# Third stage of a decoder kernel: two VectorE operations instead of three for the quantized rows, an fp32 transpose, the rounding constant taken off in the PSUM copy

## The diff under test

Before, DVE computes round(x * inv) + MAGIC, then takes MAGIC off and cuts at 127, then cuts at -127 and writes bf16, which PE transposes into a bf16 view of PSUM. After, DVE multiplies and cuts at 127, then cuts at -127 and adds MAGIC, which rounds, and the fp32 result, still with MAGIC in it, is transposed as fp32. ACT's copy out of PSUM then adds -MAGIC as a bias and writes bf16. One more constant, a 128 x 1 tile with -MAGIC, is set by POOL at the start, and four waits count 6 constants instead of 5. The tile `qxi` and the semaphore `round` are gone.

```diff
--- before.py
+++ after.py
@@ -45,6 +45,7 @@
         rhsT_sb, ident_sb, posT_sb = sb("rhsT", [D, D]), sb("ident", [D, D]), sb("posT", [D, NPOS])
         ident_bf, causal_sb = sb("ident_bf", [D, D], bf16), sb("causal", [S, HG * SK], bf16)
         kmask_sb, vmask_sb = sb("kmask", [D, HG]), sb("vmask", [SK, G * D])
+        mmagic = sb("mmagic", [S, 1])
         mhalf, half, eps2 = sb("mhalf", [S, 1]), sb("half", [S, 2]), sb("eps2", [S, 2])
         warm = sb("warm", [S, 1])
         mean_w = sb("mean_w", [D, D])
@@ -79,7 +80,7 @@
         hsq = sb("hsq", [S, DFF])
         uo, xb = ring("uo", [S, D]), ring("xb", [S, D])
         xf = ring("xf", [S, D])
-        qx, qxi = ring("qx", [S, D]), ring("qxi", [S, D], bf16)
+        qx = ring("qx", [S, D])
         qxT = ring("qxT", [D, S], bf16)
         fin = ring("fin", [S, D])
         tiny = ring("tiny", [S, 4])
@@ -183,7 +184,7 @@
             "qu0", "cap", "xn_kept", "fden", "kT0", "y_ps", "u", "ostats", "content", "added2", "added3", "added1",
             "xn", "y_half")}
         F1 = {n: sem("f1_" + n) for n in (
-            "stats", "var", "rstd", "xn", "amax", "scale", "inv", "round", "clip", "q", "qT_ps", "qT", "acc_ps",
+            "stats", "var", "rstd", "xn", "amax", "scale", "inv", "clip", "q", "qT_ps", "qT", "acc_ps",
             "deq", "deq2", "out", "stored0", "stored1")}
 
         block = ctx.enter_context(nc.Block())
@@ -294,11 +295,12 @@
         @block.gpsimd
         def _(pool):
             pool.memset(mhalf[:, :], -0.5).then_inc(consts, 1)
+            pool.memset(mmagic[:, :], -MAGIC).then_inc(consts, 1)
             pool.memset(half[:, :], 0.5).then_inc(consts, 1)
             pool.memset(eps2[:, 0:1], 0.0).then_inc(consts, 1)
             pool.memset(eps2[:, 1:2], 1e-5).then_inc(consts, 1)
             pool.memset(mean_w[:, :], 0.5 / (D * DFF)).then_inc(consts, 1)
-            pool.wait_ge(consts, 5)
+            pool.wait_ge(consts, 6)
 
             pool.memset(vmask_sb[:, :], 0.0).then_inc(vmask_set, 1)
             pool.wait_ge(vmask_set, 1)
@@ -429,7 +431,7 @@
             act.dma_start(wk0_sb[:, :], wk0T).then_inc(attn0_loaded, 16)
             for dst, src in ((kmask_sb, kmask), (causal_sb, causal)):
                 act.dma_start(dst[:, :], src).then_inc(masks_loaded, 16)
-            act.wait_ge(consts, 5)
+            act.wait_ge(consts, 6)
             load_table(ACT.Exp)
 
             def attn0(s, par):
@@ -545,7 +547,7 @@
                 t, p = s - 7, 1 - par
                 if on(t):
                     act.wait_ge(F1["qT_ps"], t + 1)
-                    act.activation(qxT[p][:, :], PS[:, 5, 256:256 + S // 2].bitcast(bf16), ACT.Copy).then_inc(F1["qT"], 1)
+                    act.activation(qxT[p][:, :], PS[:, 5, 256:256 + S], ACT.Identity, bias=mmagic[:, :], scale=1.0).then_inc(F1["qT"], 1)
                 t, p = s - 3, 1 - par
                 if on(t):
                     exp_heads(prob[p], nmax[p], ssum[p], 10, 2).then_inc(A1["probs"], 1)
@@ -661,7 +663,7 @@
                     dve.tensor_scalar(ve[p][:, 0:1], mv[p][:, 1:2], 1e-5, None, ALU.add).then_inc(sems["var"], 1)
 
             dve.wait_ge(first_loaded, 32)
-            dve.wait_ge(consts, 5)
+            dve.wait_ge(consts, 6)
             sv = [0]
 
             def link(ins):
@@ -904,11 +906,9 @@
                 t, p = s - 6, par
                 if on(t):
                     dve.wait_ge(F1["inv"], t + 1)
-                    dve.tensor_scalar(qx[p][:, :], xf[p][:, :], tiny[p][:, 1:2], MAGIC, ALU.mult, ALU.add).then_inc(F1["round"], 1)
-                    dve.wait_ge(F1["round"], t + 1)
-                    dve.tensor_scalar(xf[p][:, :], qx[p][:, :], MAGIC, 127.0, ALU.subtract, ALU.min).then_inc(F1["clip"], 1)
+                    dve.tensor_scalar(xf[p][:, :], xf[p][:, :], tiny[p][:, 1:2], 127.0, ALU.mult, ALU.min).then_inc(F1["clip"], 1)
                     dve.wait_ge(F1["clip"], t + 1)
-                    dve.tensor_scalar(qxi[p][:, :], xf[p][:, :], -127.0, None, ALU.max).then_inc(F1["q"], 1)
+                    dve.tensor_scalar(qx[p][:, :], xf[p][:, :], -127.0, MAGIC, ALU.max, ALU.add).then_inc(F1["q"], 1)
                 t, p = s - 1, 1 - par
                 if on(t):
                     dve.wait_ge(A1["hk_ps"], 2 * t + 2)
@@ -1007,7 +1007,7 @@
                 for _ in range(n):
                     mm(PS[:, 3, 0:D], mean_w[:, :], mean_w[:, :])
 
-            pe.wait_ge(consts, 5)
+            pe.wait_ge(consts, 6)
             constant_products(10)
             pe.wait_ge(first_loaded, 32)
 
@@ -1230,7 +1230,7 @@
                 if on(t):
                     pe.wait_ge(F1["q"], t + 1)
                     freed(pe, (A1["added2"], t + 6, t + 5), (A1["probT0"], t + 4, t + 3), (F1["qT"], t, t - 1))
-                    pe.transpose(PS[:, 5, 256:256 + S // 2].bitcast(bf16), qxi[p][:, :], ident_bf[:, :]).then_inc(F1["qT_ps"], 1)
+                    pe.transpose(PS[:, 5, 256:256 + S], qx[p][:, :], ident_sb[:, :]).then_inc(F1["qT_ps"], 1)
                 t, p = s - 4, par
                 if on(t):
                     pe.wait_ge(A1["probT2"], t + 1)
```

## What the kernel has to compute

```python
def _L1_ffn_ref(lhs, rhs):                      # lhs = layernorm(x)
    lhs_scale = max(|lhs| over a row, 1e-12) / 127
    rhs_scale = max(|rhs| over a column, 1e-12) / 127
    q_lhs = clip(round(lhs / lhs_scale), -127, 127).astype(int8)
    q_rhs = clip(round(rhs / rhs_scale), -127, 127).astype(int8)
    acc = dot(q_lhs, q_rhs)                     # int32
    return acc.astype(float32) * lhs_scale * rhs_scale
x = x + _L1_xattn_ref(layernorm(x), ctx_1024, ctx_1024, mask, ...)
x = x + _L1_ffn_ref(layernorm(x), L1_ffn_rhs)
```

## Baseline

| what | us |
|---|---|
| median of 3 runs (lowest, highest) | 449.82 (449.65, 452.0) |
| profiled execution: span | 447.1 |
| PE busy | 412.8 (92%) |
| PE weight load busy | 313.4 (70%) |
| DVE busy | 380.6 (85%) |
| ACT busy | 377.9 (85%) |
| POOL busy | 252.8 (57%) |
| mean granted PE clock | 0.977 of full speed |

### Profiler output for the unedited kernel

The page is one execution under the profiler, slowest core; times in us unless marked ns, Lnnn a source line. Parts: engine busy times, 40 slices in busy tenths (PEclk is TensorE's granted clock), DMA queues, the critical chain, the costliest instruction groups (busy, mean ns, idle before and its releaser), DMA issues.

```text
span 447.1 us, 16738 instructions
## 1 busy us (share of the span) xinstructions
PE 412.8 (92%) x6147; PEld 313.4 (70%) x6147; DVE 380.6 (85%) x1236; ACT 377.9 (85%) x1483; POOL 252.8 (57%) x370
## 2 busy tenths in 40 slices
PE   8999999998789998999999999999999999998771
PEld 6555565654457677877788888877888887887560
DVE  5799999989758984697779999998999999899954
ACT  1999999998945565599999999999999999999851
POOL 4388888887967651023345454644745555365765
PEclk9999999999979999999999999999999999999796
DMA  7250000000000002999667667666757847772000
GB/s 215 60 195 25 15 7 11 11 8 15 2 0 2 0 2 74 241 215 217 141 146 172 151 144 171 150 131 153 167 134 152 192 118 164 153 171 53 6 8 23
DMA packets 54392, 44.88 MB, mean 100 GB/s; under 512 B 43952, under 2 KB 49328, under 8 KB 54320
## 3 DMA queue, kind: packets, MB, share of 16 engines
q1 hardware_dynamic: 53616, 43.59, 41.1%
q10 hardware_dynamic: 704, 0.32, 0.3%
HBM read 22.92 MB, written 20.97 MB: 98 GB/s over the span
## 4 chain that ended last, share of the span: by engine, by line
PE 71%; DVE 17%; ACT 5%; issue 3%; POOL 2%; DMA 1%; SPq 1%; POOLq 0%; ACTq 0%; DVEq 0%
PE PS L1003 61%; PE PS L1213 4%; PE PS L1019 3%; PE PS L1179 1%; DMA wr<-in_wr 1%; DVE relr L753 1%; ACT prob L523 1%; DVE nmax L705 1%; DVE nmax L707 1%; POOL prob L320 1%; DVE relw L748 1%; DVE nmax L676 1%; DVE probT L683 1%; PE PS L1169 1%; DVE nmax L770 1%
## 5 line engine op out<-in xcount | busy, mean ns | idle before, releaser
L377 POOL TENSOR_TENSOR prob<-prob,rsum 128x480 f32<-128x480 f32 x64 | 66.4, 1057 | 83.1 <-DVE rsum L903 59.7
L523 ACT ACTIVATE prob<-prob,nmax 128x120 f32<-128x120 f32 x256 | 100.2, 417 | 1.8 <-DVE nmax L923 1.8
L439 ACT ACTIVATE prob<-PS,nmax 128x120 f32<-128x120 f32 x256 | 89.6, 393 | 4.2 <-DVE nmax L770 2.5
L320 POOL TENSOR_TENSOR prob<-prob,rsum 128x480 f32<-128x480 f32 x64 | 62.5, 988 | 22.8 <-DVE rsum L743 12.7
L439 ACT ACTIVATION_READ_ACCUMULATOR prob<-PS,nmax 128x1 f32 x256 | 61.2, 239 | 0.0
L523 ACT ACTIVATION_READ_ACCUMULATOR prob<-prob,nmax 128x1 f32 x256 | 56.8, 222 | 0.0
L1003 PE MATMUL PS<-xnT,wq 128*128 128x128 f32 x288 | 43.1, 286 | 2.2 <-ACT xnT L591 1.1
L1003 PE MATMUL PS<-rT,qv 64*32 64x152 f32 x2048 | 40.7, 292 | 2.5 <-issue 2.2
L1003 PE MATMUL PS<-probT,hv 120*64 120x128 f32 x512 | 36.0, 284 | 6.8 <-ACT probT L608 4.4
L1003 PE MATMUL PS<-ctx,wk 128*128 128x120 f32 x288 | 41.1, 279 | 0.0
L1003 PEld LDWEIGHTS PS<-probT,hv 120*64 120x64 f32 x512 | 28.0, 139 | 18.3 <-issue 8.0
(11 more groups left out here) (191 smaller groups left out, 1082.1 us busy)
## 6 DMA issues: line engine op xcount, KB each, us to landing
rel_scratch<-relw SPq DMA_DIRECT2D x128, 152.0 KB, 2.6
relr<-rel_scratch SPq DMA_DIRECT2D x64, 240.0 KB, 4.6
ctx<-in_ctxT SPq DMA_DIRECT2D x32, 60.0 KB, 1.9
out_x<-fin SPq DMA_DIRECT2D x16, 64.0 KB, 4.0
x_all<-in_x SPq DMA_DIRECT2D x1, 640.0 KB, 7.1
wr<-in_wr SPq DMA_DIRECT2D x1, 512.0 KB, 5.4
wq<-in_wq SPq DMA_DIRECT2D x1, 512.0 KB, 3.7
wk<-in_wk SPq DMA_DIRECT2D x1, 512.0 KB, 4.5
```

The lines of the kernel that those rows point to most:

```text
L320: return pool.tensor_tensor(pr, pr, cols(rsum[p], g, HG).unsqueeze(2).to_broadcast([S, HG, SK]), ALU.mult)
L377: return pool.tensor_tensor(pr, pr, cols(rsum[p], g, HG).unsqueeze(2).to_broadcast([S, HG, SK]), ALU.mult)
L439: last = act.activation(cols(prob[p], n, SK), cols(scores, q, SK), ACT.Exp, bias=nmax[p][:, n:n + 1], accum_out=ssum[p][:, n:n + 1])
L523: last = act.activation(cols(pr, n, SK), cols(pr, n, SK), ACT.Exp, bias=bias[:, n:n + 1], accum_out=total[:, n:n + 1])
```

## A guess before measuring

TensorE was taken to bound the third stage from about 250 to 397 us, with the chain through VectorE from 398 to 420 us; 449.8 + 0.5 - 1.2 - 0.4 = 448.7 us, range 447.3 to 450.4.

## Measured

The kernel now needs 0.6% less time.

| | before | after |
|---|---|---|
| median, us (17 runs each) | 449.82 | 447.4 |
| lowest to highest, us | 447.24 to 455.26 | 445.23 to 450.46 |
| profiled execution: span, us | 447.1 | 446.6 |
| DVE busy, us | 380.6 | 370.2 |
| PE busy, us | 412.8 | 413.0 |

The ratio is 0.994, with a 95% interval of 0.992 to 0.9961: faster by 0.6%, about 2.7 us; the medians themselves differ by 2.4 us.

The account below looks back on a forecast made before the run.

Parts of the forecast that it names:

- the case named as faster than forecast: Whole 1.8 us from 398 to 420 us comes through, with a quicker ending: near 447.4 us; chance of faster 0.17.
- The step that failed: Third stage, about 250 to 397 us: TensorE bound, VectorE slightly slack, so VectorE time saved there buys nothing.
- The fp32 transpose: Third stage: fp32 holds the chain 0.12 us, bf16 0.06; nine of sixteen transposes lie there, +0.5 us.
- The lengths of the operations: Quantizing on VectorE: new first stays short, new second about 0.97 us, one operation of 0.91 us goes.
- The ending: From 398 us: 0.91 us saved twice, two thirds counted, -1.2 us; then -0.4 us at the very end.
- 0.4 at the last tiles: Very end: two more sets on the chain, each about 0.24 us shorter, less 0.1 for last transpose and copy.

## Looking back

### Why the prediction was wrong

The forecast was 448.7 us, 1.1 us less than before and no change by half a per cent; the kernel took 447.4 us, 0.6% less, and the interval of the ratio (0.992 to 0.9961) lies wholly below 1. The time lies at the low end of the range of 447.3 to 450.4. It is also the figure, 447.4, of the case named as faster than forecast, but that is chance: that case had all of the gain in the ending, where the traces show 1.1 us; the full steps ahead of it gave 1.5. Nor do its own terms come to it: +0.5 -1.8 -0.4 is 448.1 us, and the rest had no price.

**The step that failed: that VectorE has a little slack, and that what it saves while TensorE is bound therefore buys nothing.** In full steps (the stretch in which TensorE repeats the same work every 15.7 us) this was forecast as +0.5 us for the longer transposes and nothing else. TensorE was busy 49.3 of 50 us, but the missing 1.3% was a regular stop: 0.21 us in each full step, filed as "issue" with no engine's name. The forecast read the chain of waits there as matmuls alone; ten of these pieces, 2.2 us, lie in it. Each was a wait for VectorE. The sum that empties PSUM bank 2 stood behind the three quantizing operations and a copy in VectorE's order; in the step that was looked at it ended at 315.39 us and TensorE went on at 315.48. One operation less (0.91 us) turned the order around: now VectorE waits 0.24 us for TensorE at that sum. That is the main cause of the measured outcome: the full step fell from 15.71 to 15.54 us, and the stretch of full steps from 160.5 to 159.0, 1.5 us of the 2.5 that the two traces differ by in the third stage. It would have been about 0.4 us more, had not one stop in the attention products, of 0.42 us before and 0.85 after, come out longer.

Two runs show the cause. With the three operations kept and only that sum moved ahead of the copy, the stop vanished, the full step fell to 15.48 us, and the kernel took 447.85 us, 0.9954 of the time before (0.9905 to 1.0004, which still holds 1, so here the step decides). With a third operation put back behind the two of the changed kernel, the stop came back, the full step took 15.76 us, and the kernel took 450.38 us, 1.0008 of the time before (0.997 to 1.0047).

VectorE's busy share (46 of 50 us) could not show this. An engine that is not full still holds another up where one of its operations, in program order, ends after the other engine is ready for it. The Trainium skill, in "Perfetto Trace Analysis", section Optimization Strategy, says that the same gap repeating on the engine that should be saturated can mean too little SBUF or PSUM for the next tile. Here the trace agrees: the gap of 0.21 us came once per full step, and it was the wait for one PSUM bank that was still being read. No run here gave the products another bank.

**The fp32 transpose: right.** It was forecast to cost the chain 0.06 us more in each of nine full steps; it cost 0.05 (0.11 against 0.06). With two operations and the bf16 transpose kept, the full step took 15.49 to 15.50 us instead of 15.54.

**The lengths of the operations: right.** The new first operation took 0.235 us, the new second 0.96, and 0.91 us per row tile went while the full steps lasted. That the first is short because its factor comes from a tile is not shown: in both kernels it starts 0.16 to 0.17 us before GpSimd's scaling does (312.44 against 312.61 us before, 314.15 against 314.31 after).

**The ending: the mechanism right, the size too large.** It was forecast at -1.6 us: two thirds of two operations of 0.91 us between 398 and 420 us, and 0.4 at the last tiles. From the start of the last full step's position products to the end of the span the kernel took 53.1 us before and 52.0 after, 1.1 less. Not all of that is VectorE's operation: the granted clock from 415 to 425 us was 0.72 before and 1.00 after, and at like clocks the operation was worth 0.7 to 0.8 us: 52.8 us with a third operation put back, 52.0 without (both at 1.00); 53.2 with three and the sum moved, 52.4 with two and bf16 (both at 0.66). The clock was 1.00 in both kernels with the fp32 transpose and 0.66 to 0.72 in the three with the bf16 transpose, one trace of each; whether the change brought the higher clock stays open.

VectorE did get past the second of the two groups of long operations, to the row maximum behind it, 1.4 us sooner, counted from the start of this part (398.51 to 419.51 us before, 399.08 to 418.68 after), but ScalarE, busy 22.7 of 25 us before and 23.95 after, then set the pace. At the last tile the operations take 0.5 us less, and the longer transpose and copy give back 0.3 (0.49 against 0.30 us, 0.38 against 0.29), so 0.2 is left of the 0.4; of the other row tile that was counted there, the chain after holds nothing.

The sum was thus +0.5 us for the full steps and -1.6 for the ending, where the two traces show about -1.5 and -1.1.

### What to carry to other kernels

Before calling a bound engine full, ask of every short stop that repeats once per step, above all one that the profile puts down to nothing, which semaphore the next instruction waits on, and where the instruction that releases it stands in the other engine's order. An operation saved on an engine with slack pays when something behind it frees a PSUM bank for the bound engine; then moving the freeing operation forward by one place may pay as much: here the full step fell to 15.48 us that way, and to 15.54 us by the change.

### What the runs showed of the hardware

The same kind of operation, 128x128 fp32 with immediates only, took 0.96 us while GpSimd scaled probabilities and 0.23 us when it did not. The one with a factor from a tile took 0.235 us just ahead of them, but it started before GpSimd did, so it does not show that such an operation is spared. In one step of the kernel before, GpSimd's two scalings ran from 312.61 to 314.54 us, and the two long operations ended at 313.67 and 314.62. The Trainium skill, "GPSIMD Engine Reference", section Specifications, lists SBUF interfaces shared with VectorE, with contention for VectorE instructions in a 2-port perf mode or with two SBUF inputs. These lengths agree with contention, but no trace here shows the mode of an instruction, and no run took GpSimd's work away.

The starts of the two profiled executions differ by about 2 us. In the profile after, the weights `wr` arrived at 10.94 us instead of 10.48, and the granted clock was 0.58 from 12 to 16 us, where it was 1.00 before:

```profile
12.00:16.00 4.00, 4.00 (x15) 2.83 (x15) 2.30 (x5) 3.80 (x18) 0.00 (x0) 0.58 0.29 79
```

The three experiments, one of them with the changed kernel's extra constant, reached the same transpose of the third stage at 233.4 to 233.8 us, like the kernel before. That speaks against the change as the cause, though one trace of each kernel does not settle it. It stays open why one or two steps of a run have a longer stop in the attention products: the chain shows 0.42 us before, 0.85 after, 0.14 to 1.05 in two of the other kernels and none in the one with the sum moved.
